# A two-layer block on one Trainium2 core: the second normalisation placed among layer 0's last attention steps, and layer 1's first projections among the coupling net's last steps

## The chip, the core and the metric

The kernel runs on one core of a Trainium2 chip. The metric is the device time of one execution in microseconds, the median of several runs. A core has a matrix engine (TensorE, PE in the rows; PEld are its weight loads), VectorE (DVE), ScalarE (ACT), GpSimd (POOL), and SyncE (SP), which here only issues transfers. Each engine works through its own instructions in program order and waits on semaphores for the others.

## The reference

x is (16, 256, 128) float32, xn its layer norm over the last axis. Two layers are applied, each x = x + attention(xn) * silu(ffn(xn)), with a new norm ahead of each.

```python
x = L0_attn_x
xn = _layernorm(x, axis=-1)
s = _L0_attn_ref(xn, W_qkv, W_out)          # 16 heads of 8, causal window of 32
g = _silu(_L0_ffn_ref(xn, wg, W1, b1, W2, b2))   # top-1 of 8 experts, 128-512-128, capacity, gelu
x = x + s * g
xn = _layernorm(x, axis=-1)
s = _L1_attn_ref(xn, Wq, Wk, Wv, Wo, bo, denom_bias)   # full causal, 16 heads
g = _silu(_L1_ffn_ref(xn, ...))    # the coupling net below
x = x + s * g
```

The coupling net takes the mean of xn over the 256 rows of each sequence through a small net to a gate gf, then repeats three times: out = out + coupling(gf, net(out)) * twist(out), net being 128-128-64-32-1 with gelu and a final sigmoid.

## The kernel before

All four engines have streams written out by hand. The 4096 rows lie as 32 tiles of 128; four tiles are a **chunk** (8 chunks of 512 rows, two sequences each). X holds x, XN the normalised rows, XNT their transposes, SRES layer 0's attention output, G the expert outputs gathered per row, BIG the large shared buffer of SRES, G and later U, UT and the net's tiles.

The stages, in order. **First normalisation** by chunk: VectorE takes statistics (L1179, L1183), GpSimd the inverse root (L495, L498), VectorE normalises (L1193) into the double buffer XNS, TensorE transposes (`turn_rows`, L625), ScalarE copies the transpose to XTS and XNT and the rows to XN, and TensorE makes gate logits from XTS (L633). **Layer 0's windowed attention**, sequences 0 to 7, beside the routing and its scatter. **The experts** (L876, L884). **Windowed attention, sequences 8 to 15** (`windowed(HALF, B)`): one step n per sequence, software-pipelined. VectorE's step is: largest of the first half (L1286), RD (L1275), `turn(n-1, 1)` (L1301), the division of sequence n-2 (L1279), shift (L1293), largest of the second half, `divide(n-1, 0)` (L1268, waits for TensorE's values of n-1), shift, reciprocal, `turn(n, 0)` (L1301). TensorE's is: `project(n-2)` (L666, waits for L1279), `values(n-1)` (L713, L721), scores of the first half of n+1, its successor's projections, scores of the second half (L689, L701, waits for ScalarE's L1004). GpSimd in the meantime gathers the expert rows with 32 indirect transfers (L517), then weights each chunk (L525) and multiplies it with the attention output (L530).

**Second normalisation** (L1420 the gated product, L534 the sum into X, then statistics, inverse root, normalise, transpose with `turn_rows(1, c)`, ScalarE's copy with row sums at L957), chunk after chunk, after the attention has ended. **The coupling net**: two halves p = 0, 1 of four chunks in sets A and B, in the order of `net_steps()`; its rounds k = 0 to 5 run `first` (L908), `second` (L913), `third` (L918), `fourth` (L922) on TensorE, each followed by a Gelu or Tanh on ScalarE (L1141, L1145, L1148, L1154) and the coupling on VectorE (L1458, L1464, L1467); SyncE swaps the halves of each chunk by transfer (L464). All eight chunks are loaded (L1446) ahead of the first round; the means' net (L900, L934, L938) runs in three links beside it. At the end chunks are turned back (`turn`, L929, then L1159, L1160) and gated (L1472). **Layer 1's causal attention** (`causal()`): `qk` (L766), ScalarE's copy (L1046), GpSimd's spreading of keys and queries (L550, L552) and values (L561), then scores (L792) and the exponentials (L1057); 16 steps of six units.

## Time and profile before

| what | us |
|---|---|
| median of 3 runs (631.28 to 635.39) | 632.77 |
| the profiled execution, its time | 633.12 |
| its span in the profile | 631.3 |

| stretch of the span, us | length | TensorE busy | VectorE busy | ScalarE busy | GpSimd busy | granted clock |
|---|---|---|---|---|---|---|
| 0 to 31.4, first normalisation | 31.4 | 20.5 | 19.9 | 14.7 | 12.9 | 1.00 |
| 217.5 to 294.8, windowed attention 8 to 15 | 77.3 | 57.7 | 61.2 | 57.2 | 47.3 | 0.86 |
| 294.8 to 324.1, second normalisation | 29.3 | 9.3 | 24.6 | 11.6 | 22.6 | 0.50 |
| 324.1 to 399.4, coupling net | 75.3 | 70.4 | 58.0 | 55.1 | 0.0 | 0.93 |
| 399.4 to 411.1, to the first exponential of layer 1 | 11.7 | 8.8 | 3.9 | 4.0 | 6.2 | 0.53 |
| 411.1 to 631.3, causal attention | 220.2 | 186.5 | 188.6 | 170.2 | 125.0 | 0.97 |

The granted clock is a share of TensorE's 2.4 GHz: 1.00 is the upper of its two levels, 0.50 the lower (1.2 GHz), and a stretch between them had both. A stage whose four engines are all partly idle is bound by the chain that runs through them, not by a sum of one engine's work.

### The profile page before, as it was taken

How to read it: one execution, taken by the hardware profiler on the slowest of the kernel's cores; microseconds unless marked ns; L12 is line 12 of the kernel's file. 1: busy time of each engine (PE TensorE's matmuls, PEld its weight loads, DVE VectorE, ACT ScalarE, POOL GpSimd, SP SyncE). 2: the span in 40 equal slices, each digit the busy share in tenths (PEclk: the TensorE clock that was granted, in tenths of full speed). 3: DMA queues.
4: the chain of work that ended last, by engine and by line, in shares of the span. 5: the costliest groups of instructions: out<-in, count | busy, mean ns of one | idle time of the engine just before them, and what ended most of it. 6: DMA issues, size and time to landing. Idle time of an engine off the chain costs nothing.

```text
span 631.3 us, 19827 instructions
## 1 busy us (share of the span) xinstructions
PE 506.7 (80%) x8000; PEld 347.3 (55%) x8000; DVE 440.2 (70%) x854; ACT 410.5 (65%) x1170; POOL 245.4 (39%) x258
## 2 busy tenths in 40 slices
PE   3969875888889778862378999679999999899872
PEld 3957664676777666652232223446665666556641
DVE  6688996121121279975957988498999999999980
ACT  3678993334224599953356778497888878888860
POOL 4337710000000177842820000353666666756623
PEclk9989997899999979976558999599999999999987
DMA  9511120034223122000034540000000000000000
GB/s 258 159 52 54 57 90 3 0 99 132 78 77 100 31 54 57 22 2 1 1 80 96 124 91 10 1 3 2 11 11 10 8 17 8 8 8 15 13 10 25
DMA packets 27419, 29.63 MB, mean 47 GB/s; under 512 B 4833, under 2 KB 19170, under 8 KB 27362
## 3 DMA queue, kind: packets, MB, share of 16 engines
q1 hardware_dynamic: 25314, 24.64, 14.7%
q0 software_dynamic: 2048, 4.20, 2.4%
q8 instruction: 40, 0.66, 0.5%
q14 instruction: 17, 0.14, 0.1%
HBM read 12.84 MB, written 9.70 MB: 36 GB/s over the span
## 4 chain that ended last, share of the span: by engine, by line
PE 54%; DVE 24%; issue 11%; ACT 7%; POOL 2%; DMA 1%; DVEq 0%; POOLq 0%; ACTq 0%
PE ps L815 11%; PE ps L884 7%; PE ps L792 6%; DVE BIG L1346 4%; DVE MX L1335 4%; PE ps L908 4%; PE ps L876 4%; PE ps L713 3%; ACT BIG L1115 3%; DVE BIG L1301 3%; PE ps L721 2%; PE ps L666 2%; DVE MX L1286 2%; PE ps L918 2%; PE ps L922 2%
## 5 line engine op out<-in xcount | busy, mean ns | idle before, releaser
L1057 ACT ACTIVATE PRS<-ps,MX 128x32 f32<-128x32 f32 (+5 forms) x384 | 103.5, 433 | 16.2 <-DVE MX L1335 16.2
L1335 DVE TENSOR_REDUCE MX<-ps 128x4 f32<-128x512 f32 (+7 forms) x128 | 92.0, 738 | 22.6 <-PE ps L798 22.5
L792 PE MATMUL ps<-kz,qy 64*128 64x384 f32 (+7 forms) x512 | 86.0, 449 | 5.6 <-ACT PRS L1057 2.7
L517 POOL DMA_INDIRECT BIG<-y_rows,SLOT x32 | 30.3, 947 | 145.4 <-DMA y_rows<-GATES 135.9
L1115 ACT ACTIVATE BIG<-ps,b 128x336 f32<-128x336 f32 x64 | 32.8, 541 | 56.1 <-PE ps L876 54.3
L815 PE MATMUL ps<-BIG,Vbd 128*32 128x256 f32 (+7 forms) x1024 | 55.3, 294 | 16.3 <-DVE BIG L1346 16.3
L1398 DVE TENSOR_TENSOR GATES<-ps,b 112x384 f32<-112x384 f32 x16 | 8.9, 558 | 82.7 <-PE ps L884 82.7
L1346 DVE STREAM_TRANSPOSE BIG<-PRS 128x512 f32<-128x512 f32 (+2 forms) x96 | 61.2, 664 | 0.2 <-ACT PRS L1057 0.2
L1057 ACT ACTIVATE XNS<-ps,MX 128x256 f32<-128x256 f32 (+1 forms) x128 | 47.9, 526 | 15.7 <-DVE MX L1335 15.7
L792 PEld LDWEIGHTS ps<-kz,qy 64*128 64x128 f32 x512 | 41.6, 190 | 23.0 <-issue 16.7
L550 POOL TENSOR_TENSOR kz<-qkT,cf 128x512 f32<-128x512 f32 x16 | 16.6, 1040 | 95.9 <-ACT qkT L1046 95.9
L815 PE MATMUL ps<-BIG,cf 128*32 128x256 f32 (+7 forms) x1024 | 52.2, 289 | 0.0
L884 PE MATMUL ps<-BIG 128*112 128x128 f32 x384 | 43.9, 274 | 6.1 <-ACT BIG L1115 6.1
L884 PEld LDWEIGHTS ps<-BIG 128*112 128x112 f32 x384 | 42.3, 177 | 10.3 <-issue 5.3
L815 PEld LDWEIGHTS ps<-BIG,Vbd 128*32 128x32 f32 x1024 | 26.9, 110 | 37.2 <-issue 17.3
L1286 DVE TENSOR_REDUCE MX<-ps 128x16 f32<-128x1024 f32 x32 | 38.5, 1203 | 9.5 <-PE ps L701 9.4
L876 PE MATMUL ps<-BIG 128*128 128x336 f32 x128 | 39.4, 461 | 4.0 <-DVE BIG L1393 2.3
L625 PE MATMUL ps<-cf,XNS 128*128 128x128 f32 x64 | 17.7, 432 | 30.4 <-DVE XNS L1193 30.4
L508 POOL DMA_INDIRECT xin_rows<-XN,SLOT x32 | 31.4, 981 | 25.6 <-DVE SLOT L1257 16.2
L1002 ACT ACTIVATE PRS<-ps,MX 128x32 f32<-128x32 f32 (+1 forms) x128 | 28.1, 305 | 19.5 <-DVE PRS L1293 19.1
L561 POOL TENSOR_TENSOR Vbd<-GATES,cf 128x1024 f32<-128x1024 f32 x16 | 34.1, 2130 | 12.1 <-ACT GATES L1065 12.1
L701 PE MATMUL ps<-kz,qy 64*128 64x128 f32 (+1 forms) x512 | 36.7, 287 | 1.5 <-ACT qy L984 1.4
(160 smaller groups left out, 1155.8 us busy)
## 6 DMA issues: line engine op xcount, KB each, us to landing
BIG<-BIG SPq DMA_DIRECT2D x48, 128.0 KB, 2.3
BIG<-in_L_ffn_W_dram SPq DMA_DIRECT2D x16, 256.0 KB, 3.7
xin_rows<-zeros SPq DMA_DIRECT2D x1, 2688.0 KB
BIG<-xin_rows SPq DMA_DIRECT2D x8, 336.0 KB, 5.1
y_rows<-GATES SPq DMA_DIRECT2D x8, 336.0 KB, 2.9
X<-in_L_attn_x_dram SPq DMA_DIRECT2D x4, 512.0 KB, 7.5
out_dram<-OB SPq DMA_DIRECT2D x16, 128.0 KB, 1.8
b<-in_L_ffn_b_dram SPq DMA_DIRECT2D x1, 512.0 KB, 4.6
```

What stands on the lines that cost most here:

```text
L508: pool.indirect_dma_start(xin_rows, bass.IndirectOffsetOnAxis(SLOT[:, t:t + 1], 0), XN[:, t, :], None, bounds_check=TRASH - 1, oob_is_err= ...
L561: pool.tensor_tensor(Vbd[:, par, :, :].rearrange("p k (g h d) -> p (k g) h d", h=HG, d=HD), VS[:, par, :].rearrange("p (k d) -> p k d", d= ...
L701: last = pe.matmul(both, q, kz[r:r + 64, par, :, k0:k0 + kn], start=False, stop=True, skip_group_check=True, tile_position=(r, 0))
L792: pe.matmul(both, q, kz[r:r + 64, par, :, 0:kn], start=(at == 0), stop=False, skip_group_check=True, tile_position=(r, 0))
L815: last = pe.matmul(psO[32 * g:32 * g + 32, part * S + q0:part * S + S], w, PT1[:, par, g, kb, q0:S], start=first and part == 0, stop=True, ...
L876: pe.matmul(PS[1 + (k % 4) // 2][:, k % 2, 0:C2], W1s[:, par, P * f:P * f + P], EBT[:, par, C2 * h:C2 * h + C2], start=True, stop=True).th ...
L884: t = pe.matmul(PS[3][0:ER, h, D * i:D * i + D], HT[:, f, at:at + ER], W2s[:, par, f, :], start=(f == 0), stop=(f == FC - 1))
L1057: last = act.activation(PR1[slot][:, to:to + kn], PS[slot][:, i, src:src + kn], ACT.Exp, bias=MX1[:, slot, j, i, g:g + 1])
L1115: act.activation(HT[:, f, C2 * h:C2 * h + C2], PS[1 + (k % 4) // 2][:, k % 2, 0:C2], ACT.Gelu, bias=b1[:, ds(FC * e + f, 1)]).then_inc(moe ...
L1286: dve.tensor_reduce(MX[:, u, :], PS[u][:, :, :].rearrange("p g (j k) -> p (g j) k", k=64), AX.X, ALU.max, negate=True).then_inc(A.largest_ ...
L1335: a = dve.tensor_reduce(MX1[:, slot, j, :, :], PS[slot][:, :, at:at + 2 * kn].rearrange("p i (g k) -> p i g k", g=2), AX.X, ALU.max, negat ...
L1346: a = dve.transpose(PT1[:, par, :, 0:j + 1, 32 * j:32 * j + 32], PR1[slot][:, 2 * at:2 * at + 4 * kn].rearrange("p (g k q) -> p g k q", g= ...
```

## The change

It leaves what is computed as it is and moves it.

- The second normalisation of chunks 0 to 4 runs inside the windowed attention's steps 9 to 15: tanh on ScalarE in step c+9 into XN (not into its own buffer), gated product on VectorE in step c+10, statistics one step later, normalise two steps later; GpSimd's gathers are issued by chunk between its other work. Chunks 5, 6 and 7 are finished inside the net's first rounds. Statistics buffers are per chunk now. The eight windowed steps are written out (`unrolled`), not looped.
- The net begins with the chunks that are ready: half 1 loads set B in round 1, and the means' net runs in two parts, 12 sequences and 4.
- The constants for the net are made ahead of the windowed attention.
- Layer 1's `qk(0)`, its copy and its spreading on GpSimd run inside the net's last steps, the waits on the net's gates are replaced by waits on its last copies (`t5`), and the exponential of the bias comes after the net.
- In the first normalisation VectorE writes XN directly, TensorE starts a chunk's transposes after two of its four tiles, logits are read from XNT, and ScalarE makes one copy per chunk instead of three.

```diff
 def net_steps():
...
-    starts = "0load0A 0load1A 1load0A 1load1A 0load0B 0load1B 1load0B 1load1B 0first0 0first1 1first0 0second 1first1 0third 0fourth0 0fourth1"
+    starts = "0load0A 0load1A 1load0A 1load1A 0load0B 0load1B 0first0 0first1 1first0 0second 1first1 0third 0fourth0 0fourth1"
...
+    late = goes.replace("0second", "0second 1load0B 1load1B")
     for k in range(end + 1):
-        for word in (starts if k == 0 else ends if k == end else goes).split():
+        for word in (starts if k == 0 else late if k == 1 else ends if k == end else goes).split():
...
+            fetch(0)
+            fetch(1)
+            for c in (0, 1, 2):
+                fetch(c + 2)
+                weigh(c)
+                product(c)
+            add_gated(0)
+            fetch(5)
+            weigh(3)
+            product(3)
+            add_gated(1)
+            inverse_root(1, 0)
+            fetch(6)
+            weigh(4)
+            product(4)
+            add_gated(2)
+            inverse_root(1, 1)
+            fetch(7)
+            weigh(5)
+            add_gated(3)
+            inverse_root(1, 2)
+            product(5)
+            weigh(6)
+            add_gated(4)
+            inverse_root(1, 3)
+            weigh(7)
+            product(6)
+            add_gated(5)
+            inverse_root(1, 4)
+            inverse_root(1, 5)
+            add_gated(6)
+            inverse_root(1, 6)
+            product(7)
+            add_gated(7)
+            inverse_root(1, 7)
...
+                    widen(n, par)
+                    expand(n, par)
                     for p in (0, 1):
                         pool.wait_ge(ffn[p]["gate"], CHUNKS // 2)
-                    widen(n, par)
-                    expand(n, par)
...
                 for t in range(CT):
-                    last = pe.transpose(PS[0][:, par, P * t:P * t + P], XNS[:, par, t, :], const["ident"])
+                    if t % 2 == 0:
+                        pe.wait_ge(m["half"], 2 * c + t // 2 + 1)
+                    last = pe.transpose(PS[0][:, par, P * t:P * t + P], XN[:, CT * c + t, :], const["ident"])
+                last.then_inc(m["turned"], 1)
...
-                pe.wait_ge(m["staged"], c + 1)
+                pe.wait_ge(m["cols"], c + 1)
...
-                    last = pe.matmul(PS[1][:, par, 8 * t:8 * t + 8], XTS[:, par, P * t:P * t + P], wg[:, :],
+                    last = pe.matmul(PS[1][:, par, 8 * t:8 * t + 8], XNT[:, CW * c + P * t:CW * c + P * t + P], wg[:, :],
...
                         values(n - 1, 1 - par)
+                    if not left and begin:
+                        pe.wait_ge(A.probs_made, A.U * n + 1)
+                        turn_new(0)
+                        turn_new(1)
                     if not left:
                         project(A, w_out0, n - 1, 1 - par)
                         values(n, par)
+                    if not left and begin:
+                        turn_new(2)
+                        turn_new(3)
+                        pe.wait_ge(norm[1]["cols"], 1)
+                        turn_new(4)
+                    if not left:
                         project(A, w_out0, n, par)
...
+                if begin:
+                    unrolled(begin, end, step)
...
                     for u in range(A.U):
+                        if age == 0 and u == 1:
+                            pe.wait_ge(ffn[1]["t5"], CHUNKS // 2)
                         scores(n, par, u)
...
+                if early == "qk":
+                    pe.wait_ge(ffn[0]["t5"], CHUNKS // 2)
+                    qk(0, 0)
+                elif early == "v":
+                    v(0, 0)
+                else:
+                    each_late(pe, step)
...
+                if (step, p, k, s) == ("first", 0, 0, 1):
+                    pe.wait_ge(norm[1]["cols"], 2)
+                    turn_new(5)
+                if (step, p, k) == ("second", 0, 0):
...
+                    mean_second(0)
+                if (step, p, k) == ("third", 0, 0):
+                    mean_third(0)
+                if (step, p, k, s) == ("fourth", 0, 0, 1):
+                    pe.wait_ge(norm[1]["cols"], 4)
+                    turn_new(6)
+                if (step, p, k) == ("second", 0, 1):
+                    pe.wait_ge(ffn[1]["g3"], 1)
+                    turn_new(7)
...
+                if (step, p, k, s) == ("turn", 1, 0, 1):
+                    causal("qk")
+                if (step, p, k, s) == ("turn", 1, 1, 1):
+                    causal("v")
+
+            causal("")
...
-                if i == 0:
-                    after(act, m["logits"], c - 1)
-                    act.activation(XTS[:, par, :], PS[0][:, par, :], ACT.Copy).then_inc(m["staged"], 1)
...
-                if i == 0:
-                    act.activation(XN[:, CT * c:CT * c + CT, :], XNS[:, par, :, :], ACT.Copy).then_inc(m["kept"], 1)
+                act.activation(XNT[:, CW * c:CW * c + CW], PS[0][:, par, :], ACT.Copy).then_inc(m["cols"], 1)
+
+            def keep_new(c):
+                m, (i, half) = norm[1], TURN_AT[c]
+                act.wait_ge(m["turned"], c + 1)
+                for b in (0, 1):
+                    a = act.activation(XNT[:, CW * c + S * b:CW * c + S * b + S], PS[i][:, half, S * b:S * b + S], ACT.Copy,
+                                       accum_out=CTX[:, 2 * c + b:2 * c + b + 1])
+                a.then_inc(m["cols"], 1)
+
+            def tanh_of(c):
+                act.wait_ge(norm[1]["weighted"], c + 1)
+                act.activation(XN[:, CT * c:CT * c + CT, :], G[:, CT * c:CT * c + CT, :], ACT.Tanh).then_inc(norm[1]["tanh"], 1)
...
                     probs(n, par, 1)
+                    if begin and n >= HALF + 1:
+                        tanh_of(n - HALF - 1)
+                    if not left and begin:
+                        keep_new(0)
+                        keep_new(1)
                     if not left:
                         keep(n - 1, 1 - par)
+                    if not left and begin:
+                        tanh_of(7)
+                        keep_new(2)
+                        keep_new(3)
+                        keep_new(4)
+                    if not left:
                         keep(n, par)
...
+                if early == "qk":
+                    take_qk(0, 0)
+                else:
+                    act.wait_ge(second_in, 16 * N_SECOND)
+                    act.activation(ebias[:, :], ebias[:, :], ACT.Exp).then_inc(bias_made, 1)
+                    act.wait_ge(bias_made, 1)
+                    each_late(act, step)
...
+                if (step, p, k, s) == ("turn", 1, 1, 0):
+                    causal("qk")
...
-                a.then_inc(m["rows"], 1)
+                    if i == 0 and t % 2:
+                        a.then_inc(m["half"], 1)
+                if i == 1:
+                    a.then_inc(m["rows"], 1)
...
                     turn(n, par, 0)
+                    c = n - HALF - 2
+                    if begin and c >= 0:
+                        if c >= 2:
+                            normalise(1, c - 2)
+                        gate(c)
+                        if c >= 1:
+                            statistics(1, c - 1)
                     if not left:
                         divide(A, n - 1, 1 - par, 2)
                         turn(n, par, 1)
                         divide(A, n - 1, 1 - par, 3)
+                    if not left and begin:
+                        statistics(1, 5)
+                        normalise(1, 4)
+                    if not left:
                         for part in range(4):
...
-            windowed(HALF, B)
...
-            dve.wait_ge(L0.out_taken, B)
...
-            dve.wait_ge(norm[1]["cols"], CHUNKS)
+            windowed(HALF, B)
...
+                    dve.wait_ge(norm[1]["cols"], first_chunk + s + 1)
                     dve.tensor_copy(U[:, first_chunk + s, :], XNT[:, c0:c0 + CW]).then_inc(f["state"], 1)
...
+                if (step, p, k, s) == ("load", 0, 0, 1):
+                    normalise(1, 5)
+                if (step, p, k, s) == ("load", 1, 0, 1):
+                    gate(6)
+                if (step, p, k, s) == ("load", 0, 1, 0):
+                    statistics(1, 6)
+                    gate(7)
+                if (step, p, k, s) == ("load", 0, 1, 1):
+                    normalise(1, 6)
+                    statistics(1, 7)
+                if (step, p, k) == ("second", 0, 0):
+                    normalise(1, 7)
```

VectorE, windowed attention, from the middle of step 14 on (DT is `divide(n-1, 0)`, the last BIG of a step `turn(n, 0)`, MX<-ps the next step's largest). Before:

```order
L1268 STREAM_TRANSPOSE DT<-ps 128x256 [waits a0_pv_made]
L1293 TENSOR_TENSOR PRS<-ps,MX 128x4x192 [waits a0_largest_found]
L1272 RECIPROCAL RC<-DT 128x32 [waits a0_divided]
L1301 STREAM_TRANSPOSE BIG<-PRS 128x4x224 [waits a0_pv_made,a0_probs_made]
L1286 TENSOR_REDUCE MX<-ps 128x16 [waits a0_scores_made]
L1275 STREAM_TRANSPOSE RD<-RC 128x256 [waits a0_divided]
```

and now:

```order
L1412 STREAM_TRANSPOSE DT<-ps 128x256 [waits a0_pv_made]
L1437 TENSOR_TENSOR PRS<-ps,MX 128x4x192 [waits a0_largest_found]
L1416 RECIPROCAL RC<-DT 128x32 [waits a0_divided]
L1445 STREAM_TRANSPOSE BIG<-PRS 128x4x224 [waits a0_pv_made,a0_probs_made]
L1326 TENSOR_SCALAR XN<-X,MV,RS 128x128 [waits n1_scale]
L1326 TENSOR_SCALAR XN<-X,MV,RS 128x128 x3
L1338 SCALAR_TENSOR_TENSOR XN<-XN,BIG 128x512 [waits n1_product,n1_tanh]
L1315 BN_STATS ST<-X 128x6 [waits n1_added]
L1315 BN_STATS ST<-X 128x6 x3
L1319 BN_AGGR MV<-ST 128x2 [waits n1_summed]
L1319 BN_AGGR MV<-ST 128x2 x3
L1430 TENSOR_REDUCE MX<-ps 128x16 [waits a0_scores_made]
```

Between `turn(n, 0)` and the next step's first reduction stand now the normalise of chunk c-2, the gated product of chunk c and the statistics of chunk c-1.

GpSimd, the gathers and what follows them (DMA rows are single indirect transfers, x4 is a chunk). Before, all gathers stand ahead of all arithmetic:

```order
L517 DMA BIG<-y_rows,SLOT 128x128 [waits m_y_stored1,m_y_stored0]
L517 DMA BIG<-y_rows,SLOT 128x128 x31
L525 TENSOR_TENSOR BIG<-BIG,PROB 128x512 [waits gathered0]
L530 TENSOR_TENSOR BIG<-BIG 128x512 [waits a0_out_taken,n1_weighted]
L525 TENSOR_TENSOR BIG<-BIG,PROB 128x512 [waits gathered1]
L530 TENSOR_TENSOR BIG<-BIG 128x512 [waits a0_out_taken,n1_weighted]
```

and now, one chunk's turn in the middle of the attention:

```order
L505 TENSOR_SCALAR VE<-MV 128x4 [waits n1_stats]
L507 TENSOR_TENSOR RS<-VE,powc 128x4 [waits n1_shifted]
L526 DMA BIG<-y_rows,SLOT 128x128 x4
L532 TENSOR_TENSOR BIG<-BIG,PROB 128x512 [waits gathered4]
L539 TENSOR_TENSOR BIG<-BIG 128x512 [waits a0_out_taken,n1_weighted]
L544 TENSOR_TENSOR X<-X,XN 128x512 [waits n1_gated]
L505 TENSOR_SCALAR VE<-MV 128x4 [waits n1_stats]
L507 TENSOR_TENSOR RS<-VE,powc 128x4 [waits n1_shifted]
L526 DMA BIG<-y_rows,SLOT 128x128 x4
```

What was one block of 32 transfers is cut into fours, and the sum into X, the inverse root and the product of three different chunks stand between them.

TensorE at the end of the net (cf,BIG is a `turn`, xT,w_qkv 128x256 is `qk`, w_qkv,xT 32x32 is `v`, kz,qy are layer 1's scores). Before:

```order
L929 MATMUL ps<-cf,BIG 128x128 [waits f1_t5,f1_state]
L929 MATMUL ps<-cf,BIG 128x128 x3
L929 MATMUL ps<-cf,BIG 128x128 [waits f1_t5,f1_state]
L929 MATMUL ps<-cf,BIG 128x128 x3
L766 MATMUL ps<-xT,w_qkv 128x256 [waits a1_x_staged,f0_gate]
L766 MATMUL ps<-xT,w_qkv 128x256
L776 MATMUL ps<-w_qkv,xT 32x32 [waits a1_k_ready]
L776 MATMUL ps<-w_qkv,xT 32x32 x31
L792 MATMUL ps<-kz,qy 128x256 [waits a1_q_ready,f1_gate]
```

and now:

```order
L1013 MATMUL ps<-cf,BIG 128x128 [waits f1_state]
L1013 MATMUL ps<-cf,BIG 128x128 x3
L830 MATMUL ps<-xT,w_qkv 128x256 [waits a1_x_staged,f0_t5]
L830 MATMUL ps<-xT,w_qkv 128x256
L1013 MATMUL ps<-cf,BIG 128x128 [waits f1_t5,f1_state]
L1013 MATMUL ps<-cf,BIG 128x128 x3
L1013 MATMUL ps<-cf,BIG 128x128 [waits f1_t5,f1_state]
L1013 MATMUL ps<-cf,BIG 128x128 x3
L840 MATMUL ps<-w_qkv,xT 32x32 [waits a1_k_ready]
L840 MATMUL ps<-w_qkv,xT 32x32 x31
L856 MATMUL ps<-kz,qy 128x256 [waits a1_q_ready]
```

`qk` moved ahead of the last two turns and `v` behind them, and the scores wait for `a1_q_ready` alone and no longer for `f1_gate`.

## Rows read from the trace of the kernel before

**Rows 1.** DVE in layer 0's attention, timeline: start us, us, what [idle before]

```profile
272.94 0.45 DVE L1268 STREAM_TRANSPOSE DT<-ps 128x256 f32<-128x256 f32 x1 [0.64 <-PE ps L721]
...
274.41 1.05 DVE L1301 STREAM_TRANSPOSE BIG<-PRS 128x896 f32<-128x896 f32 x1
```

**Rows 2.** PE in the same step and the next, timeline

```profile
270.35 0.71 PE L666 MATMUL ps<-w_out,oT 128*128 128x128 f32 x4 [0.84 <-DVE oT L1279]
...
271.86 1.00 PE L721 MATMUL ps<-BIG,cf 128*32 128x256 f32 x24
...
276.27 0.39 PE L689 MATMUL ps<-maskw,ident 64*128 64x512 bf16 x2 [2.18 <-ACT PRS L1004]
...
278.40 1.22 PE L666 MATMUL ps<-w_out,oT 128*128 128x128 f32 x4 [0.63 <-DVE oT L1279]
...
281.18 1.81 PE L721 MATMUL ps<-BIG,cf 128*32 128x256 f32 x24
```

**Rows 3.** second normalisation, chain of waits in order of time: start us, us, what

```profile
303.66 0.60 DVE GATES L1420
...
305.45 1.00 DVE XNS L1193 x4
306.46 0.60 DVE GATES L1420
```

**Rows 4.** PE, last matmuls of layer 0's attention, timeline

```profile
293.55 0.71 PE L666 MATMUL ps<-w_out,oT 128*128 128x128 f32 x4 [1.91 <-DVE oT L1279]
```

**Rows 5.** POOL by lines: count | busy us, mean ns | idle before

```profile
L517 POOL DMA_INDIRECT BIG<-y_rows,SLOT x32 | 30.3, 947 | 145.4 <-DMA y_rows<-GATES 135.9 <-issue 9.4
L530 POOL TENSOR_TENSOR BIG<-BIG 128x512 f32<-128x512 f32 x7 | 8.9, 1278 | 8.9 <-ACT BIG L1009 8.4
L525 POOL TENSOR_TENSOR BIG<-BIG,PROB 128x512 f32<-128x512 f32 x8 | 8.3, 1043 | 0.0
...
L534 POOL TENSOR_TENSOR X<-X,GATES 128x512 f32<-128x512 f32 x8 | 10.4, 1311 | 1.7 <-DVE GATES L1420 1.7
L498 POOL TENSOR_TENSOR RS<-VE,powc 128x4 f32<-128x4 f32 x8 | 8.3, 1035 | 0.7
```

**Rows 6.** PE by stretches: start:end, us, PE busy, granted clock

```profile
276.30:283.00 6.70, 6.05 (x110) 0.57 0.01 2
411.50:413.00 1.50, 0.01 (x2) 1.00 0.00 0
```

**Rows 7.** PE: first matmul of the coupling net, and of its second round

```profile
324.13 2.08 PE L908 MATMUL ps<-BIG,cn_w 128*128 128x512 f32 x2
...
335.48 2.05 PE L908 MATMUL ps<-BIG,cn_w 128*128 128x512 f32 x2 [0.86 <-ACT BIG L1154]
```

**Rows 8.** the coupling net: us, busy of PE, PEld, DVE, ACT, POOL, granted clock

```profile
324.10:399.40 75.30, 70.39 (x205) 20.97 (x204) 57.95 (x111) 55.13 (x90) 0.00 (x0) 0.93 0.39 84
```

**Rows 9.** end of the net, start of causal attention: timelines of PE, ACT, POOL

```profile
394.12 0.65 PE L929 MATMUL ps<-cf,BIG 128*128 128x128 f32 x4
...
399.52 2.07 PE L766 MATMUL ps<-xT,w_qkv 128*128 128x256 f32 x4
...
405.50 1.54 PE L792 MATMUL ps<-kz,qy 64*128 64x256 f32 x8 [2.07 <-POOL qy L552]
...
409.80 1.28 ACT L1057 ACT_TABLE_LOAD   x1
...
402.46 1.04 POOL L550 TENSOR_TENSOR kz<-qkT,cf 128x512 f32<-128x512 f32 x1 [81.49 <-ACT qkT L1046]
403.46 1.89 POOL L552 TENSOR_TENSOR qy<-qkT,cf 128x1024 f32<-128x1024 f32 x1
```

**Rows 10.** PE timeline of the first normalisation

```profile
11.63 1.11 PE L625 MATMUL ps<-cf,XNS 128*128 128x128 f32 x4 [1.02 <-DVE XNS L1193]
...
24.58 1.10 PE L625 MATMUL ps<-cf,XNS 128*128 128x128 f32 x4
...
27.04 1.09 PE L625 MATMUL ps<-cf,XNS 128*128 128x128 f32 x4
```

254 lines of the change are left out of this document (133 added, 121 removed).

## Prediction, made before the changed kernel had run

> **What bounds the kernel now.** I read the page first, then the busy time by stretches, then the chain of waits, and last the timelines around the two edges of the change. The stretches show which stages are full: the coupling net is a TensorE stage (busy 70.4 of 75.3 us [rows 8]), the causal attention is full on VectorE and TensorE, and the second normalisation and the 11.7 us between the net and the first exponential of layer 1 are full on nothing. There the chain decides. In the second normalisation it goes round VectorE: gated product, statistics, normalise, and the next gated product comes 306.46 - 303.66 = 2.80 us after the last [rows 3]. From the end of the attention's last matmul (293.55 + 0.71 = 294.3 [rows 4]) to the net's first (324.13 [rows 7]) TensorE, which bounds the next stage, has nothing but eight groups of transposes: 29.8 us. That is what the change goes for.
>
> In the windowed attention the chain goes round VectorE and TensorE. VectorE's division releases TensorE's projection and values, these release the next reduction of VectorE. The reader should see two waits there: VectorE waits 0.64 us for TensorE's values, in the middle of the step, ahead of DT; TensorE waits 0.84 us for the division [rows 1, 2]. The new VectorE work is put behind the last transposition of a step (the second of [rows 1]), so it lies outside the stretch in which VectorE waits and is hidden by nothing.
>
> **First normalisation: 0.9 us less.** TensorE is nearly full there. Six chunk periods from 11.63 to 27.04 take 15.4 us, where an unstalled one takes 27.04 - 24.58 = 2.46 [rows 10], so stalls on VectorE's rows are 15.4 - 14.8 = 0.6 us; starting after two of four tiles is about half of a normalise (1.00 us [rows 3]) earlier for the first transposes, but VectorE's constants now come behind the first normalise and take part of that back. I take 0.9, bounds 0 and 1.5. ScalarE's dropped copies are worth nothing: TensorE's work covers them.
>
> **Windowed attention: 17.4 us more.** A full set (normalise, gated product, statistics) costs VectorE the 2.80 us of the chain. Step 10 gets a gated product (0.60), step 11 that and statistics (305.45 - 303.66 = 1.8), steps 12 to 15 a full set each: 0.6 + 1.8 + 4 x 2.8 = 13.6 us [rows 3]. What is put behind step 15 (statistics of 5, normalise of 4, 2.2 us) lies in VectorE's wait for the last values. ScalarE's tanh stands behind its last exponential of a step, where it now waits for VectorE longer than before, so it costs nothing.
>
> GpSimd must keep pace, since statistics wait for its sum into X and normalise for its root. Its step is four gathers at 0.947 us and 0.30 between them (9.4/31), 5.0 us, then 1.04 + 1.28 + 1.31 + 1.04 = 4.67 for weight, product, sum and root, about 10 us with the small add [rows 5], against VectorE's 8.05 + 2.80 = 10.85. (8.05 is the distance of the two projections in rows 2, 278.40 - 270.35.) It keeps up, with under 1 us to spare; following both queues from the first gather I find one wait, of 0.4 us, at the first root in step 12. Queued behind a late root would be the rest of VectorE's step, and behind that TensorE's projection and values. I add 0.4; bounds 0 and 2.
>
> The clock is the term that I am least sure of. TensorE's wait before the projection grows from 0.84 to 0.84 + 2.80 = 3.64 us. The trace shows that a gap of 2.18 us was followed, within 1 us of work, by the lower of the two levels (276.27 and after: granted 0.57 in the stretch 276.30 to 283.00, upper level before), and that 1.50 us kept the upper one [rows 2, 6]. A burst at the lower level is dear at one place: from the projection's start to the end of the values it took 281.18 + 1.81 - 278.40 = 4.6 us, and 271.86 + 1.00 - 270.35 = 2.5 at the upper level, and VectorE waits for it: 2.1 us [rows 2]. Steps 12, 13 and 14 can newly lose this (step 15 and the drain ran at the lower level already). Where the drop falls late in the burst only a part is lost, so I take 1.1 a step, 3.4 us; bounds 0 and 6.3. The Trainium skill, "TensorE: Matmul & The Clock Gate", section on HAM oscillation, tells of a kernel whose every burst behind a wait starts at the lower clock; by that rule all three steps pay in full, 6.3 instead of 3.4. The trace half agrees: this wait is longer than one that cost the clock, but it has no such burst in a steady step.
>
> 13.6 + 0.4 + 3.4 = 17.4.
>
> **From the attention's end to the net's start: 29.1 us less.** The last projection ended at 294.3. Five groups of transposes come in around it; two lie in TensorE's wait for the division, three follow the values and run beside VectorE's last division. I give 0.7 us for them. The net's first matmul then follows at 294.3 + 0.7 = 295.0 instead of 324.1, before the shift of 17.4: at 312.4, so 11.7 us earlier, both terms together.
>
> **Net: 3.4 us more.** TensorE bounds it, so each added matmul counts: transposes of chunks 5, 6, 7 at 0.65 [rows 9] are 1.95; the means' net in two parts adds three tiny matmuls, for which the transposes are an upper bound (0 to 1.9), I take 0.9. In round 0, 335.48 - 324.13 = 11.35 us long [rows 7], VectorE has now 2 x 2.80 us for chunks 6 and 7 and waits for GpSimd's product of chunk 7, which waits for the last output. TensorE's round 1 starts on ScalarE's tanh, not on VectorE, and needs chunk 5 only for its second matmul; I give 0.55 for waits. ScalarE's Gelu table is now loaded behind the net's first matmul, 1.28 us [rows 9] beside the next three groups of TensorE. VectorE is busy 58 of 75 us in the net [rows 8] and can take in 5.6 us over the rounds. Bounds 1.5 and 7.5.
>
> **Net to layer 1: 4.7 us less.** Before, from `qk` (399.52) to the first exponential (409.80 + 1.28 = 411.1) 11.6 us pass [rows 9]: `qk`, copy, GpSimd's two spreads (1.04 + 1.89, TensorE waits 2.07 for them), scores, the next `qk` and copy, table. Now `qk` lies among the last turns, its copy (0.6) behind the last turn but one, so the spreads start at about 399.7 instead of 402.46, 2.8 us, and the table load comes before the first maximum is there, 1.3; with a `qk` at the upper level for one part, 4.7. Bounds 2.5 (only one of the two) and 5.9.
>
> **Sum.** -0.9 - 11.7 + 3.4 - 4.7 = -13.9 us. Against its own execution (span 631.3, 1.8 outside, 633.1) that is 619.2; the median is 0.4 lower, so **619**.
>
> **The rivals.**
> The clock stays up: nothing of the 3.4 is paid, 615.5. For it: two waits of 1.5 us cost nothing. Against: 2.18 us did.
> The clock is down in every burst from step 12 on, into the net's opening and the hand-over: 2.9 more in the steps, about 1.5 more behind them (`qk` and scores at the lower level), 623.5.
> The late chunks stall the net: TensorE waits in rounds 0 and 1 for rows or columns of chunks 5 to 7, since product 7, gated product, sum, statistics, root and normalise form one chain of about 7 us over two engines. Net at its bound, 4.1 more: 623; with half a clock 627.
> No gain: VectorE's work is only moved from one full place to another and TensorE pays the clock at every step and in the net: 627 to 634. Against it: the old stage left TensorE idle, and what is put into the net does not extend the chain of a stage that TensorE bounds.
> Slower than before: GpSimd falls behind. Its 10 us step is queued in order, so gathers that take 2.5 us each instead of 1.25 make a step of 15 us, 4.1 over VectorE's 10.85, in five steps 20 us: 639. It decides from a gather of about 2.2 us on. For it: GpSimd's operations now meet VectorE's gated products and normalises. Against: all 32 gathers took 0.95 us beside VectorE's work. The Trainium skill, "GPSIMD Engine Reference", Key points, says that GpSimd shares its SBUF interfaces with VectorE and contends with VectorE instructions of two SBUF inputs; by it the gated products could slow GpSimd. In rows 3 and 5 the two met in the old stage at 1.31 us for a sum, so the trace shows no such price.
>
> **How the numbers follow.** Forecast 0.45; clock stays up 0.18; clock down everywhere 0.17; stalled net 0.12; no gain 0.04; slower 0.04. With every term at its good bound the time is 632.8 - 1.5 - 15.5 + 1.5 - 5.9 = 611; with 1 in 10 left out above, 627. The range 612 to 627 leaves out no more than 2 in 10. About 1% is what a measurement of this kernel can tell from no change; 626.4 is 1% faster. Faster: 0.45 + 0.18 + 0.17 + most of 0.12, 0.89; same 0.07; slower 0.04.
>
> **What would show it.** Right, if the changed profile has VectorE's steps 12 to 14 at 10.9 us plus up to 2; the net's first matmul at about 311; round 0 at 12 to 14 us; the net's last turn about 9 us earlier than now; and the first exponential within 8 us of it. The clock term is wrong if TensorE's projections in steps 12 to 14 all take 0.71 or all 1.22. GpSimd's term is wrong if VectorE's normalise waits for RS in more than one step. The forecast as a whole fails if the net's first matmul comes after 318, or if TensorE is idle for over 4 us in the net's first two rounds.

## The result, and the profile after

| | before | after |
|---|---|---|
| median us | 632.77 | 626.87 (626.21 to 629.03, 5 runs) |
| profiled execution, its time and span | 633.12, 631.3 | 629.03, 627.2 |
| ratio of the times | | 0.9918, 95% interval 0.9892 to 0.9944 |

The changed kernel is 0.8% faster; 619 was forecast, 2.2% faster. By the prediction's own border of 1% (626.4) that is still on the side of no change, to which it had given 0.07. The profiled execution of after is the slowest of its five, so the stages below account for 4.1 us of span; the medians differ by 5.9. Medians here and below are over all executions of a kernel; experiments 11 and 15 had one in a slower state each, without which they are 629.79 and 624.55.

The span is cut at three marks that both kernels have: VectorE's first reduction of the second windowed attention, the net's first matmul, and the four matmuls of the first layer in which round 2 of the net ends and round 3 begins (356.21 before, 354.80 after).

| part of the span | before | after | forecast | measured |
|---|---|---|---|---|
| start to the windowed attention 8 to 15 | 217.53 | 217.26 | -0.9 | -0.3 |
| attention and second normalisation, to the net's first matmul | 106.60 | 96.83 | -11.7 | -9.8 |
| net, rounds 0 to 2 | 32.08 | 40.71 | +3.4 | +8.6 |
| round 3 to the end: net's end, hand-over, causal attention | 275.09 | 272.40 | -4.7 | -2.7 |
| sum | 631.3 | 627.2 | -13.9 | -4.1 |

Every part moved the way it was forecast, but each saving was smaller and the one cost larger. More than half of the 9.8 us that are missing (13.9 less 4.1) lie in the net's first three rounds. Timeline of VectorE after, steps 12 to 15 (start us, us, what, and in brackets the idle time before it):

```profile
253.44 1.19 DVE L1430 TENSOR_REDUCE MX<-ps 128x16 f32<-128x1024 f32 x1
...
260.66 0.45 DVE L1412 STREAM_TRANSPOSE DT<-ps 128x256 f32<-128x256 f32 x1 [2.24 <-PE ps L772]
...
263.10 1.07 DVE L1326 TENSOR_SCALAR XN<-X,MV,RS 128x128 f32<-128x128 f32 x4
...
265.89 1.19 DVE L1430 TENSOR_REDUCE MX<-ps 128x16 f32<-128x1024 f32 x1
...
273.56 0.45 DVE L1412 STREAM_TRANSPOSE DT<-ps 128x256 f32<-128x256 f32 x1 [2.71 <-issue]
...
276.01 1.76 DVE L1326 TENSOR_SCALAR XN<-X,MV,RS 128x128 f32<-128x128 f32 x4
...
279.48 1.19 DVE L1430 TENSOR_REDUCE MX<-ps 128x16 f32<-128x1024 f32 x1
...
287.16 0.45 DVE L1412 STREAM_TRANSPOSE DT<-ps 128x256 f32<-128x256 f32 x1 [2.71 <-PE ps L772]
...
292.39 1.19 DVE L1430 TENSOR_REDUCE MX<-ps 128x16 f32<-128x1024 f32 x1
...
300.07 0.45 DVE L1412 STREAM_TRANSPOSE DT<-ps 128x256 f32<-128x256 f32 x1 [2.70 <-PE ps L772]
```

The steps (distance of the first reductions 253.44, 265.89, 279.48, 292.39) are 12.45, 13.59 and 12.91 us long, not 10.85. The set costs what was forecast (the gap from 263.10 to 265.89 is 2.79 us), but ahead of DT VectorE waits 2.24 and three times 2.7 us where it waited 0.64 [rows 1], and one normalise takes 1.76 instead of 1.07. TensorE after, the same steps, the attention's end and the net's start:

```profile
256.48 1.04 PE L717 MATMUL ps<-w_out,oT 128*128 128x128 f32 x4 [2.61 <-DVE oT L1423]
...
268.92 1.22 PE L717 MATMUL ps<-w_out,oT 128*128 128x128 f32 x4 [3.64 <-DVE oT L1423]
...
282.51 1.22 PE L717 MATMUL ps<-w_out,oT 128*128 128x128 f32 x4 [4.32 <-DVE oT L1423]
...
295.42 1.22 PE L717 MATMUL ps<-w_out,oT 128*128 128x128 f32 x4 [2.89 <-DVE oT L1423]
...
307.20 1.22 PE L717 MATMUL ps<-w_out,oT 128*128 128x128 f32 x4 [5.64 <-DVE oT L1423]
...
314.09 1.88 PE L988 MATMUL ps<-BIG,cn_w 128*128 128x512 f32 x4
```

All four projections of steps 12 to 15 run at or into the lower level (1.04 and 1.22 against 0.71), behind waits of 2.6 to 4.3 us; [rows 2] had one such burst. The net's first matmul comes at 314.09, where 324.13 stood [rows 7].

The net's opening, by stretches: its ends, its length, then the busy time (and number of instructions) of PE, PEld, DVE, ACT and POOL, the granted clock, DMA share, GB/s. First rounds 0 and 1 before (round 2 was 10.09 us at clock 1.00), then rounds 0, 1 and 2 after, and a stretch in the last two:

```profile
324.13:335.48 11.35, 9.71 (x22) 3.10 (x23) 4.72 (x15) 6.32 (x12) 0.00 (x0) 0.80 0.85 184
335.48:346.12 10.64, 10.64 (x27) 2.55 (x27) 8.08 (x16) 6.38 (x10) 0.00 (x0) 0.85 0.24 50
```
```profile
314.09:326.02 11.93, 8.85 (x34) 3.93 (x33) 7.93 (x30) 8.24 (x21) 5.26 (x5) 0.96 0.62 133
326.02:340.27 14.25, 12.89 (x36) 3.58 (x35) 13.97 (x34) 8.49 (x20) 2.17 (x4) 0.86 0.38 81
340.27:354.80 14.53, 14.53 (x32) 3.90 (x31) 7.90 (x18) 7.48 (x12) 0.00 (x0) 0.70 0.31 67
338.40:348.70 10.30, 10.30 (x16) 2.65 (x15) 7.47 (x17) 3.71 (x7) 0.00 (x0) 0.51 0.61 132
```

The last row is the thing to see: 10.3 us at the lower level with TensorE busy throughout. Round 0 is nearly as forecast (11.9 against 12 to 14), but round 1 takes 14.3 instead of 10.6 and round 2 14.5 instead of 10.1. What stands around it, after, on TensorE, VectorE and GpSimd:

```profile
325.14 1.08 PE L676 MATMUL ps<-cf,XN 128*128 128x128 f32 x4 [2.07 <-DVE XN L1326]
...
336.17 1.13 PE L988 MATMUL ps<-BIG,cn_w 128*128 128x512 f32 x2 [1.36 <-DVE BIG L1583]
...
340.27 2.08 PE L988 MATMUL ps<-BIG,cn_w 128*128 128x512 f32 x2
```
```profile
317.94 0.87 DVE L1315 BATCH_NORM_STATS2 ST<-X 128x6 f32<-128x128 f32 x4 [1.16 <-POOL X L544]
...
322.00 0.69 DVE L1338 SCALAR_TENSOR_TENSOR XN<-XN,BIG 128x512 f32<-128x512 f32 x1 [2.78 <-POOL BIG L539]
...
322.94 2.05 DVE L1326 TENSOR_SCALAR XN<-X,MV,RS 128x128 f32<-128x128 f32 x4
...
335.70 0.75 DVE L1583 COPY BIG<-XNT 128x512 f32<-128x512 f32 x2
```
```profile
316.52 1.38 POOL L544 TENSOR_TENSOR X<-X,XN 128x512 f32<-128x512 f32 x1 [6.76 <-DVE XN L1338]
...
320.63 1.26 POOL L539 TENSOR_TENSOR BIG<-BIG 128x512 f32<-128x512 f32 x1
322.77 1.38 POOL L544 TENSOR_TENSOR X<-X,XN 128x512 f32<-128x512 f32 x1 [0.88 <-DVE XN L1338]
```

VectorE stands still 1.16 us for GpSimd's sum of chunk 6 and 2.78 us for its product of chunk 7, which is queued behind the inverse root of chunk 6. So the rows of chunk 6 come late (TensorE waits 2.07), and VectorE's own queue is full from there: busy 14.0 of 14.3 us in round 1. Behind this wait TensorE is at the lower level for a first, short time (the transposes at 325.14 take 1.08 us, those of chunk 7 at the upper level 0.66). It waits once more, 1.36 us, for the loads of half 1 (335.70), and 2 us later it drops to the lower level for the 10.3 us.

### The profile page after: what moved, and what is told of

It reads as the page before. It is cut to its first block, busy times and chain, and to the rows that moved or that the text cites. A ratio compares the mean times of both kernels' runs of the same rounds, so it can differ in the third digit from the quotient of the medians.

```text
span 627.2 us, 19724 instructions
## 1 busy us (share of the span) xinstructions
PE 511.4 (82%) x8006; PEld 351.2 (56%) x8006; DVE 444.8 (71%) x857; ACT 402.5 (64%) x1157; POOL 246.7 (39%) x258
## 4 chain that ended last, share of the span: by engine, by line
PE 53%; DVE 27%; issue 10%; ACT 6%; POOL 2%; DMA 1%; DVEq 0%; POOLq 0%; ACTq 0%
PE ps L879 11%; PE ps L952 7%; PE ps L856 7%; DVE MX L1493 5%; DVE BIG L1504 5%; PE ps L944 4%; DVE BIG L1445 4%; PE ps L988 3%; PE ps L764 3%; ACT BIG L1234 3%; PE ps L772 3%; DVE MX L1430 2%; PE ps L717 2%; PE ps L684 2%; PE ps L1006 2%
## 5 line engine op out<-in xcount | busy, mean ns | idle before, releaser
L856 PEld LDWEIGHTS ps<-kz,qy 64*128 64x128 f32 x512 | 41.7, 191 | 22.3 <-issue 15.0
L952 PEld LDWEIGHTS ps<-BIG 128*112 128x112 f32 x384 | 42.3, 177 | 10.3 <-issue 5.3
L717 PE MATMUL ps<-w_out,oT 128*128 128x128 f32 x64 | 14.3, 357 | 32.7 <-DVE oT L1423 32.7
L752 PEld LDWEIGHTS ps<-kz,qy 64*128 64x128 f32 x512 | 36.8, 205 | 2.9 <-ACT qy L1085 1.9
```

The costliest lines, as they stand in the source:

```text
L752: last = pe.matmul(both, q, kz[r:r + 64, par, :, k0:k0 + kn], start=False, stop=True, skip_group_check=True, tile_position=(r, 0))
L856: pe.matmul(both, q, kz[r:r + 64, par, :, 0:kn], start=(at == 0), stop=False, skip_group_check=True, tile_position=(r, 0))
L952: t = pe.matmul(PS[3][0:ER, h, D * i:D * i + D], HT[:, f, at:at + ER], W2s[:, par, f, :], start=(f == 0), stop=(f == FC - 1))
```

## The experiments

Every run is cut at the same marks. This table has the median, the ratio to the kernel before with its interval, and the three marks' distances in the one profiled execution of each (A: attention and second normalisation; N: net's rounds 0 to 2; R: the rest). Executions of one kernel can differ by more than the stages do: the ten of experiment 10 took 624.66 to 631.45 us at granted clocks of 0.919 to 0.946, the four of experiment 9 only 609.19 to 610.90. So A, N and R tell what happened in one execution. R alone, in the fourteen profiles whose code is the changed kernel's from round 3 on (after, 1 to 6 and 8 to 14), lies between 271.37 and 272.73.

| run | median us | ratio | A | N | R |
|---|---|---|---|---|---|
| before | 632.77 | | 106.60 | 32.08 | 275.09 |
| after | 626.87 | 0.9918 [0.9892, 0.9944] | 96.83 | 40.71 | 272.40 |
| 1 set ahead of DT | 618.83 | 0.9798 [0.9752, 0.9845] | 89.12 | 35.91 | 271.58 |
| 2 TensorE busy in its waits | 616.87 | 0.9753 [0.9704, 0.9801] | 88.77 | 35.91 | 272.09 |
| 3 late chunks earlier | 621.18 | 0.9798 [0.9770, 0.9827] | 96.93 | 35.46 | 271.44 |
| 4 late chunks light | 620.92 | 0.9824 [0.9794, 0.9855] | 96.63 | 35.29 | 271.43 |
| 5 first net wait filled | 627.49 | 0.9924 [0.9903, 0.9946] | 96.69 | 40.76 | 272.39 |
| 6 = 2 + 3 + drain filled | 614.20 | 0.9710 [0.9680, 0.9740] | 86.51 | 37.06 | 272.51 |
| 7 hand-over undone | 628.71 | 0.9927 [0.9890, 0.9965] | 94.71 | 39.10 | 274.45 |
| 8 = 1 + 3 + GpSimd's order | 611.39 | 0.9683 [0.9643, 0.9723] | 88.58 | 32.27 | 272.24 |
| 9 = 6 + round 1 filled | 610.02 | 0.9650 [0.9629, 0.9671] | 87.31 | 32.28 | 271.55 |
| 10 after, 1.5 us delay | 627.35 | 0.9922 [0.9892, 0.9953] | 99.23 | 35.90 | 272.06 |
| 11 after, 3.0 us delay | 629.84 | 0.9944 [0.9913, 0.9975] | 95.93 | 40.75 | 272.36 |
| 12 = 8 + drain filled | 611.25 | 0.9651 [0.9620, 0.9682] | 86.72 | 35.46 | 271.37 |
| 13 = 12 + round 1 filled | 610.44 | 0.9659 [0.9594, 0.9724] | 86.69 | 32.27 | 272.73 |
| 14 = 9, GpSimd's sum apart | 611.76 | 0.9678 [0.9655, 0.9701] | 87.26 | 35.96 | 271.55 |
| 15 after, gates deferred | 625.81 | 0.9909 [0.9874, 0.9945] | 95.55 | 35.90 | 270.70 |
| 16 = 9, gates deferred | 609.13 | 0.9625 [0.9606, 0.9645] | 88.72 | 33.80 | 272.48 |

### The windowed steps: what is the 2 us wait ahead of DT?

**Experiment 2** gives TensorE something to do in its wait: four matmuls whose result nothing reads.

```diff
                     scores(n, par, 1)
+                    if begin and n >= HALF + 3:
+                        for i in range(4):
+                            pe.matmul(PS[3][:, 0, 256:512], const["ident"], cf[:, 0:256], start=True, stop=True)
                     if age == 2:
                         project(A, w_out0, n - 2, par)
```

> The changed kernel with one addition: in windowed steps 11 to 15 TensorE runs four matmuls of 128x256 fp32 (about 2.1 us at the upper level, results not read by anyone) behind the scores of the second half, in its wait for the division. Theory (clock): projection and values stay at the upper level (0.71 and 2.1 us instead of 1.22 and 3.4), VectorE's wait ahead of DT goes back to 0.64 in steps 12 to 15: 6 to 8 us less than the changed kernel, about 620 us. Rival (VectorE's or GpSimd's contention sets the step, the clock is only a symptom): step length stays at 12.4 to 13.6 us, 627. Rival (the gap is not what lowers the clock): projections still take 1.22 us, 627 or slightly more.

TensorE, then VectorE, in step 13:

```profile
263.16 2.00 PE L799 MATMUL ps<-cf 128*128 128x256 f32 x8
266.87 0.71 PE L717 MATMUL ps<-w_out,oT 128*128 128x128 f32 x4 [1.72 <-DVE oT L1426]
```
```profile
263.84 1.19 DVE L1433 TENSOR_REDUCE MX<-ps 128x16 f32<-128x1024 f32 x1
...
269.46 0.45 DVE L1415 STREAM_TRANSPOSE DT<-ps 128x256 f32<-128x256 f32 x1 [0.65 <-PE ps L772]
...
274.69 1.19 DVE L1433 TENSOR_REDUCE MX<-ps 128x16 f32<-128x1024 f32 x1
```

Projections take 0.71 us, the wait is 0.65, and the last three steps are 10.84, 10.85 and 10.84 us long: the prediction's 10.85 without any clock loss. The time is 10 us below the changed kernel, more than the 6 to 8 expected; part A gave 8.1, and N 4.8, to which the experiments on the net come back. So the clock, and not contention or GpSimd, made the wait ahead of DT.

**Experiment 1** takes the loss off the path in another way: the set is moved into the wait.

```diff
                     largest(n, par, 1)
+                    c = n - HALF - 2
+                    if begin and c >= 0:
+                        if c >= 2:
+                            normalise(1, c - 2)
+                        gate(c)
+                        if c >= 1:
+                            statistics(1, c - 1)
                     if age:
                         divide(A, n - 1, 1 - par, 0)
...
                     turn(n, par, 0)
-                    c = n - HALF - 2
...
```

> The changed kernel with one edit: in the eight windowed steps VectorE's set for the second normalisation (normalise, gated product, statistics) stands ahead of DT (the division's first transposition) instead of behind the first transposition to BIG. Nothing is left out. Theory (clock and place): in steps 12 to 15 of the changed kernel VectorE waits 2.24, 2.71, 2.71 and 2.70 us ahead of DT, because TensorE's projection and values run at the lower clock level after a gap of 2.6 to 4.3 us (4.6 us instead of 2.5). With the set in that wait the lower level costs nothing: steps of 10.2 us instead of 12.4 to 13.6, steps 10 and 11 shorter by 0.6, in all 9 to 11 us less than the changed kernel, about 617 us. Rival (GpSimd or ScalarE sets the pace): GpSimd's step is 10.0 us long, so normalise and statistics would wait for it, and steps stay at 11.5 or more: 3 us less at most, 624. Rival (no effect of place): VectorE's waits move to the reduction or to the second transposition, step length unchanged, 627.

The gain is 8 us, a little under the first theory's 9 to 11; in the profiled execution, the fastest of its four (615.56), A is 7.7 lower and N, whose code is untouched, 4.8. Steps 11 to 14 are 11.39, 11.48, 10.18 and 10.67 us long: projections of 1.22 us still occur (258.42 and 290.75) but VectorE no longer waits ahead of DT. Steps 11 and 12 hold waits for GpSimd, the first rival in part: statistics waited 1.16 us for its sum, normalise 1.28 us for its root. Step 11 is even longer than the changed kernel's 9.83, as its gated product also took 1.74 us instead of 0.65, beside GpSimd's product.

```profile
251.78 0.87 DVE L1315 BATCH_NORM_STATS2 ST<-X 128x6 f32<-128x128 f32 x4 [1.16 <-POOL X L544]
...
261.64 1.33 DVE L1326 TENSOR_SCALAR XN<-X,MV,RS 128x128 f32<-128x128 f32 x4 [1.28 <-POOL RS L507]
```

### The net's opening: queue, work or clock?

**Experiment 3** starts the late chunks' chain earlier; **experiment 4** leaves order alone and leaves out three of the four tiles in VectorE's late statistics and normalises, so its output is not the reference's.

```diff
             add_gated(6)
-            inverse_root(1, 6)
             product(7)
+            inverse_root(1, 6)
             add_gated(7)
...
                         normalise(1, 4)
+                        gate(6)
...
                 if (step, p, k, s) == ("load", 1, 0, 1):
-                    gate(6)
-                if (step, p, k, s) == ("load", 0, 1, 0):
                     statistics(1, 6)
                     gate(7)
```

> The changed kernel with the order of the late chunks' work changed, nothing left out: gated product 6 stands behind normalise 4 (in VectorE's wait for the last values), gated product 7 right behind statistics 6 ahead of the last two loads, and GpSimd's product 7 ahead of its inverse root 6. Theory (queue): in the changed kernel VectorE stands still for 1.16 and 2.78 us for GpSimd between the loads and round 0's end, so normalise 6 comes late, TensorE waits 2.07 us for it, and round 1 starts with a backlog and runs into the lower clock level for 10 us. With the chain started earlier round 0 takes 10 to 10.5 us instead of 11.9 and rounds 1 and 2 lose 3 us less: 4 to 5 us less than the changed kernel, about 622.5. Rival (work): VectorE's added work itself fills round 1 (15.8 busy of 16.8 us), so only the 2 us of TensorE's wait can come back, and part of them is lost again: 0 to 1.5 us less, 626.

```diff
             def statistics(i, c):
...
-                for t in range(CT):
+                tiles = range(1) if i == 1 and c >= 6 else range(CT)
+                for t in tiles:
...
             def normalise(i, c):
...
-                for t in range(CT):
+                for t in range(1) if i == 1 and c >= 5 else range(CT):
```

> The changed kernel with work left out in the net's opening: statistics of chunks 6 and 7 and normalise of chunks 5, 6 and 7 handle one of their four tiles, so VectorE has about 4.3 us less there; order, waits, GpSimd's and TensorE's work are as in the changed kernel, and the output is not the reference's. Theory (queue): the two waits for GpSimd stay, so round 0 stays near 11 us (normalise 6 ends 1.5 us earlier, and TensorE waits about 0.6 instead of 2.07), and rounds 1 and 2 give back part: 2 to 3 us less than the changed kernel. Theory (work): VectorE is no longer full in round 1, TensorE waits nowhere in rounds 1 and 2, its clock stays up: 5 us less or more, 622 or below.

Both take 5.3 us out of N. With all its work in a better order the opening takes 35.5 us, with 3.8 us less work in the old order 35.3. So the amount of work was not what bounded it: a better order with all of it brings as much. TensorE's idle time in the opening falls from 4.4 to 2.1 and 2.0 us; the other 3 us are clock. That part can't be put down to the order: experiments 1, 2 and 10, with the opening's code and its two waits unchanged, reached 35.9 as well. Neither 3 nor 4 got to 32: a wait in round 1 is left in both (0.84 and 0.68 us), and behind it a stretch of about 7 us at the lower level.

**Experiment 5** fills TensorE's waits in the changed kernel's opening.

```diff
                     pe.wait_ge(norm[1]["cols"], 4)
+                    for i in range(3):
+                        pe.matmul(PS[1][:, 1, 256:512], const["ident"], cf[:, 0:256], start=True, stop=True)
                     turn_new(6)
...
                 if (step, p, k) == ("third", 0, 1):
+                    pe.wait_ge(norm[1]["cols"], 8)
+                    for i in range(2):
+                        pe.matmul(PS[1][:, 1, 256:512], const["ident"], cf[:, 0:256], start=True, stop=True)
                     mean_first(1)
```

> The changed kernel with one addition: in the net's opening TensorE runs three matmuls of 128x256 fp32 (results not read by anyone) ahead of its wait for the rows of chunk 6, and two ahead of the means' second part in round 1, which lie in its waits of 2.07 and 1.36 us. Theory (waits cost the clock): in the changed kernel the lower level stands from 338.4 to 348.7 us because of the waits ahead of it; with them filled the stretch is gone, the part from the net's first matmul to round 3 falls from 40.7 to about 36 us, about 622. Rival (something else lowers the clock there, or any filled wait is replaced by real delay): the low stretch stays, 627 or up to 1 us more.

The first wait (2.07 us) was filled but for 0.50 us, and N is still 40.76: the short drop behind it is gone, and the second wait grew. That one was not filled, as the two matmuls ran before it began and 1.75 us of it were left. The long low stretch belongs to the second wait alone, if to one.

**Experiments 6 and 9** test that. Six joins 2 and 3 and fills TensorE's wait in the drain, the part behind step 15 in which the last two sequences are finished; nine adds to six only the second piece:

```diff
                         turn_new(1)
+                    if not left and begin:
+                        for i in range(8):
+                            pe.matmul(psQK[:, 0:256], const["ident"], cf[:, 0:256], start=True, stop=True)
                     if not left:
                         project(A, w_out0, n - 1, 1 - par)
...
                 if step == "first":
+                    if (p, k, s) == (1, 1, 0):
+                        pe.wait_ge(f["t4"], 1)
+                        for i in range(2):
+                            pe.matmul(PS[0][:, 0, 0:256], const["ident"], cf[:, 0:256], start=True, stop=True)
                     pe.wait_ge(f["state"], state_before(k, s))
```

> The changed kernel with the additions of the second and the order of the third experiment (four matmuls in TensorE's wait in steps 11 to 15; gated product 6, gated product 7 and GpSimd's product 7 earlier), and eight further matmuls of 128x256 fp32 in TensorE's wait of 6 us ahead of the last projection but one. Nothing is left out. If the causes add up: windowed steps of 10.85 us, the last values at the upper level (2 us less), round 0 at 10 us and no low stretch in rounds 1 and 2: from the 616.9 of the second experiment 3 to 5 us less, about 613. If the net's low stretch is a matter of phase only: it may come back as in the third experiment (335 to 342 us), then about 616.

> The sixth experiment with one addition: two matmuls of 128x256 fp32 (1.0 us at the upper level, results not read by anyone) in TensorE's wait of 0.85 us in round 1, ahead of the first layer of chunk 6 (in the sixth experiment that wait was followed by about 10 us at the lower level, 924 to 935 tenths of it in rounds 1 and 2, while TensorE was busy throughout). Theory (that wait is what the lower level follows): the low stretch is gone, net's first matmul to round 3 takes 32.5 us instead of 37.1, about 610. Rival (so small a wait can't matter, the level falls for what stood before it, or by where the moment falls): the low stretch stays, 614 to 615.

Experiment 6, TensorE's wait in round 1 and a stretch behind it; then the whole opening of experiment 9:

```profile
321.36 1.13 PE L994 MATMUL ps<-BIG,cn_w 128*128 128x512 f32 x2 [0.85 <-DVE BIG L1590]
```
```profile
323.90:333.50 9.60, 9.60 (x14) 2.33 (x13) 7.20 (x16) 3.40 (x7) 0.00 (x0) 0.50 0.62 132
```
```profile
303.57:335.85 32.28, 31.00 (x103) 10.37 (x101) 29.11 (x78) 24.37 (x54) 7.20 (x8) 1.00 0.53 115
```

A wait of 0.85 us, filled with 1.0 us of useless matmuls, was worth 4.8 us (N 37.06 to 32.28), and the time fell by 4.2 us, to 610.0. With no wait in round 1 and the upper level throughout, the changed net's opening is only 0.2 us longer than before, the three added transposes, three small matmuls and a filler of about 1 us included; the opening before had clocks of 0.80 and 0.85 in its first two rounds, which the prediction had not set against it.

**Experiments 10 and 11** ask whether the size of a wait decides. They delay the second windowed attention (eleven with `range(6)`) and leave all else.

```diff
             pe.wait_ge(moe["y"], 2 * EXPERTS)
+            for i in range(3):
+                pe.matmul(PS[2][:, 1, 0:256], const["ident"], cf[:, 0:256], start=True, stop=True)
             windowed(HALF, B)
```

> The changed kernel with a delay and nothing else: three matmuls of 128x256 fp32 (1.5 us, results not read by anyone) on TensorE ahead of the second windowed attention. Theory (the moment decides): the same waits in steps 11 to 15 and in the net's opening fall at another moment, so some of them lose or win their clock: the net's opening takes 36 instead of 40.7 us, or steps change by 1 to 2 us, and the time differs from 627 + 1.5 by up to 5 us to the lower side. Rival (the size of a wait alone decides): all stretches stay as they are, 628.5.

> As the tenth, with six matmuls (3.0 us). Theory (the moment decides): another picture again, or the old one back; rival: 630.

```profile
328.10 0.63 PE L676 MATMUL ps<-cf,XN 128*128 128x128 f32 x4 [1.95 <-DVE XN L1328]
...
339.11 1.12 PE L990 MATMUL ps<-BIG,cn_w 128*128 128x512 f32 x2 [1.29 <-DVE BIG L1585]
```
```profile
317.04:352.94 35.90, 31.54 (x99) 9.98 (x97) 29.62 (x79) 24.70 (x55) 7.42 (x9) 0.95 0.48 103
```

In ten almost the same two waits (1.95 and 1.29 us) stand in the opening as in after (2.07 and 1.36), and the long low stretch is not there: N is 35.90, 4.8 less. In exchange A is 2.4 longer, so the time is unchanged: step 11 took 11.43 us instead of 9.83, with a wait of 2.23 us ahead of DT, and step 12 14.47 instead of 12.45, with a normalise of 2.62 us beside GpSimd's weight and product. In eleven the opening is 40.75 again. So the size of a wait does not decide alone; the moment at which it falls, or what TensorE did before, must count too, and these runs don't part the two. In the profiles a wait of 0.31 to 1.75 us in round 1 was followed by a low stretch of some 7 to 10 us in after and in 3, 4, 5, 6, 7, 11, 12 and 14, and by none in 1, 2, 8 and 10; without that wait (9, 13, 15, 16) none came there. In 15 a low stretch of some 7 us came earlier, with the wait of 2.08 us at the end of round 0, and N is 35.90. In 16 the level fell for some 3 us at the end of round 0, behind waits of 0.46 and 0.28 us that cost 9 and 13 nothing.

### The two together, and GpSimd beside VectorE

**Experiment 8** is 1 and 3 with GpSimd's order changed, as here, for every chunk. **Experiment 12** adds the drain's fillers of six (seven of them), **experiment 13** to that the two of round 1.

```diff
             fetch(5)
+            inverse_root(1, 0)
+            add_gated(1)
             weigh(3)
             product(3)
-            add_gated(1)
-            inverse_root(1, 0)
             fetch(6)
```

> The changed kernel with the edit of the first experiment (VectorE's set ahead of DT), the order of the third in the net's opening, and GpSimd's order changed so that sum and inverse root come right behind the gathers of a chunk, ahead of weight and product. Nothing is left out. Theory: the first experiment's steps of 11.4 and 11.5 us held waits for GpSimd of 1.16 and 1.28 us; with these gone steps 11 to 15 take 10.2 us, 2.5 us less, and the net's opening 1 to 2 us less: 614 to 615. Rival (VectorE's operations slow down beside GpSimd's, wherever they stand): gated product and normalise take 1.3 to 1.7 us each instead of 0.7 and 1.07, steps stay at 10.7 to 11.4: 618.

> The eighth experiment with seven matmuls of 128x256 fp32 (3.5 us at the upper level, results not read by anyone) in TensorE's wait of 5.2 us ahead of the last projection but one. Nothing is left out. Theory (clock): the last projection but one and its values take 2.6 instead of 4.6 us and the transposes of chunks 2 to 4 run in 1.6 instead of 2.05, so the net starts 1.5 to 2 us earlier: about 609.5. Rival (VectorE's work in the drain is what sets its length): 611.4 as before.

> The twelfth experiment with the two matmuls of the ninth in round 1 (TensorE's wait there is 0.85 us; in the twelfth a low stretch of 8 us followed it and the net's opening took 35.5 us). Nothing is left out. Theory (the wait in round 1 costs the clock): opening 32.3 us, 3 us less than the twelfth, about 608. Rival: the low stretch comes elsewhere or stays, 611. If the two ways of dealing with the windowed steps (set ahead of DT; matmuls in the wait) are worth the same, this is within 1 us of the ninth's 610.0 less nothing; if the place is worth more, below it.

In eight steps 11 to 14 take 10.05, 11.96, 10.60 and 10.11 us: the waits for GpSimd are gone, but the rival holds in part. The gated product of step 11 takes 1.64 us, the normalises of steps 12 and 13 take 2.95 and 1.59; that of step 12 runs beside GpSimd's weight and product. VectorE, then GpSimd:

```profile
256.69 2.95 DVE L1331 TENSOR_SCALAR XN<-X,MV,RS 128x128 f32<-128x128 f32 x4
```
```profile
256.92 1.04 POOL L532 TENSOR_TENSOR BIG<-BIG,PROB 128x512 f32<-128x512 f32 x1
258.03 1.27 POOL L539 TENSOR_TENSOR BIG<-BIG 128x512 f32<-128x512 f32 x1
```

Twelve did what its theory said of the drain (A 86.72, 1.9 less) and lost it again in the net (N 35.46, a low stretch behind a wait of 0.85 us). Thirteen got that back (N 32.27). Its interval is wide (0.9594 to 0.9724) and holds the medians of 8, 9 and 12: no difference between the two cures of the windowed steps can be seen. Eight is also the one profile in which a wait in round 1 was left (0.73 us) and the opening still took 32.27 us at the upper level.

**Experiment 14** parts two operations that ran side by side in nine.

```diff
+            pool.wait_ge(norm[1]["rows"], 7)
             add_gated(7)
```

> The ninth experiment with one wait more: GpSimd's sum of chunk 7 waits for VectorE's normalise of chunk 6, so that the two no longer run side by side. Nothing is left out. In the ninth normalise 6 took 2.05 us beside that sum and normalise 5 and 7 took 1.11 and 1.10 alone. Theory (VectorE's normalise slows down beside a GpSimd operation of two inputs): normalise 6 takes 1.1 us; GpSimd's sum comes about 1.1 us later, so the time stays within 0.5 us of 610. Rival (chunk 6 is slow for another reason, such as the transfers of the swaps, which run at the same time): it stays at 2.05 us.

VectorE's normalise of chunk 6 in nine, GpSimd's sum beside it, and the normalise in fourteen, ahead of the sum:

```profile
308.80 2.05 DVE L1336 TENSOR_SCALAR XN<-X,MV,RS 128x128 f32<-128x128 f32 x4 [0.36 <-POOL RS L507]
```
```profile
308.73 1.27 POOL L544 TENSOR_TENSOR X<-X,XN 128x512 f32<-128x512 f32 x1
```
```profile
313.20 1.12 DVE L1337 TENSOR_SCALAR XN<-X,MV,RS 128x128 f32<-128x128 f32 x4 [0.35 <-POOL RS L507]
```

2.05 us become 1.12. The theory holds for the normalise; the swaps' transfers ran in both (DMA share 0.95 and 0.99 beside it). The time does not stay within 0.5 us of 610 as expected: the median is 1.7 us above nine's. In the profiled execution, the slowest with 617.29, a wait of 0.31 us is left in round 1 and N is 35.96.

### The hand-over to layer 1

**Experiment 7** puts the first projections behind the last turn again.

```diff
-                if (step, p, k, s) == ("turn", 1, 0, 1):
-                    causal("qk")
-                if (step, p, k, s) == ("turn", 1, 1, 1):
-                    causal("v")
+            causal("qk")
+            causal("v")
             causal("")
```

> The changed kernel with the hand-over to layer 1 undone: first query and key projection, its copy and the value projection stand behind the last turn again (the waits and the table load stay as changed). Nothing is left out. Prediction's term: 4.7 us, so about 631.5. From the changed trace: the first exponential came 3.9 us earlier than the net's end accounts for, and 1.2 of it were given back in the causal attention: 2.7 to 3.9 us slower than the changed kernel, 629.5 to 631. Rival (GpSimd's spreading bounds the start whatever the order): less than 1 us slower, 627.5.

R is 274.45 instead of 272.40: the hand-over is worth 2.0 us in the trace, or 1.7 to 3.1 against the spread of R in the other profiles. The time, 1.8 us over the changed kernel with overlapping intervals, says no more. The changed kernel, GpSimd and VectorE at the hand-over, and VectorE's same six products before:

```profile
397.86 1.09 POOL L592 TENSOR_TENSOR kz<-qkT,cf 128x512 f32<-128x512 f32 x1 [69.33 <-ACT qkT L1161]
398.91 2.34 POOL L594 TENSOR_TENSOR qy<-qkT,cf 128x1024 f32<-128x1024 f32 x1
```
```profile
396.77 8.17 DVE L1611 SCALAR_TENSOR_TENSOR XN<-BIG 128x512 f32<-128x512 f32 x6
404.86 0.87 DVE L1493 TENSOR_REDUCE MX<-ps 128x4 f32<-128x512 f32 x2
```
```profile
398.18 3.69 DVE L1472 SCALAR_TENSOR_TENSOR XN<-BIG 128x512 f32<-128x512 f32 x6
```

GpSimd's spreads start early, as forecast, but VectorE's last six gated products now stand beside them and take 8.17 us; before they took 3.69. GpSimd's second spread takes 2.34 instead of 1.89 [rows 9]. The first scores are complete at 402.95 and VectorE's reduction starts at 404.86. **Experiment 15** moves the four gated products of half 1 behind the first two reductions, in the changed kernel; **experiment 16** does so in nine.

```diff
                     for u in range(A.U):
                         largest(n, par, u)
+                        if age == 0 and u < 2:
+                            gate_late(late_gates[u])
```

`gate_late` holds the two gated products of one step of the net.

> The changed kernel with one move, nothing left out: VectorE's last four gated products (half 1 of the net) stand behind the first two reductions of layer 1's first sequence instead of ahead of them. Theory (the hand-over is held up by VectorE): in the changed kernel VectorE's last six gated products take 8.17 us beside GpSimd's spreads instead of the 3.69 of the kernel before, and so the first reduction starts at 404.86, 1.9 us after the first scores are complete. With four of them behind, the first exponential comes 1.5 to 1.9 us earlier after the net's last turn, and round 3 to the end of the span takes about 271 instead of 272.4 us: 1 to 2 us less, 625.5. Rival (GpSimd's spreading alone bounds the start, which VectorE's slow products only fill): no change, 627.

> The ninth experiment (TensorE kept busy in its waits, late chunks earlier) with the same move of the last four gated products. Nothing is left out. Theory: 1 to 2 us less than the ninth's 610.0, about 608.5. Rival: 610.

In fifteen the four take 1.28 us a pair, the second spread 1.89, and R is 270.70: 1.7 less than after, 0.7 below the lowest of the other profiles. Counted from ScalarE's last copy of the net, the first reduction starts 2.3 us sooner (4.41 against 6.72), but the first exponential only 0.8 (6.85 against 7.63; 1.5 to 1.9 were expected), as ScalarE's copy of the next `qk` now stands right ahead of it. In both GpSimd's next spread waits for the deferred products; in sixteen R is 272.48, 0.9 more than in nine. The medians (1.1 and 0.9 us lower) lie inside the intervals. What held the first reduction up is shown; a gain in time is not. Sixteen and nine are the fastest versions, 609.1 and 610.0, 3.75% and 3.5% below the kernel before.

## Why the prediction was right and wrong, step by step

The forecast was 619 and the median is 626.87, at the very end of the range of 612 to 627. The direction was right and the parts moved as forecast, but the gain was 0.8% where 2.2% was forecast, 5.9 of 13.8 us by the medians. Two steps of the prediction failed, the clock in the windowed steps and the net, and the hand-over was sized too large.

**First normalisation, -0.9.** TensorE after, timeline of the first normalisation and its end:

```profile
11.55 1.20 PE L668 MATMUL ps<-cf,XN 128*128 128x128 f32 x4 [1.99 <-DVE XN L1326]
...
30.54 2.05 PE L709 MATMUL ps<-xT,w_qkv 128*128 128x256 f32 x4
```

Layer 0's first projection starts at 30.54 instead of 31.20, 0.7 earlier, and TensorE waits 1.99 us for chunk 1's rows where it waited 1.02, as the constants behind the first normalise let expect. At the windowed attention 0.3 are left; the profiles of other runs with the same code up to there reach that mark between 215.05 and 220.73, so this can't be read from one. Plausible in size, too small to confirm.

**Windowed attention, VectorE's 13.6.** Right: experiment 2's steps are 10.84 to 10.85 against 10.85.

**GpSimd, +0.4 for one wait.** No wait of VectorE for a root in any step, so 0. The rival in which it falls behind failed on its gathers, which kept their pace. This is the row of the page, to be read against [rows 5]:

```profile
L526 POOL DMA_INDIRECT BIG<-y_rows,SLOT x32 | 30.8, 963 | 145.1 <-DMA y_rows<-GATES 136.4
```

What the prediction missed is that the two slow each other down the other way round: normalise 1.76 instead of 1.07 in step 13 (0.7 us), 2.05 in the net, 8.17 instead of 3.69 for six gated products at the hand-over. It had asked only whether GpSimd would suffer. The Trainium skill, "SBUF — State Buffer", section "Who interferes with whom", says that a VectorE `tensor_scalar` in a two-port mode, and a VectorE operation with two SBUF inputs beside a GpSimd operation that reads SBUF, contend for one shared pair of ports: whoever comes first holds it for its whole instruction and the other waits. Experiment 14 agrees for the normalise, with 2.05 against 1.12. So does experiment 4, where a normalise of a single tile took 1.29 us beside GpSimd's sum of 1.38, and 0.34 alone.

**Clock in the steps, +3.4.** This step failed: "where the drop falls late in the burst only a part is lost, so I take 1.1 a step". The waits ahead of DT grew by 1.60, 2.07 and 2.07 us, 5.7 in all; only the first drop came late. The prediction had the row for a full loss (2.1) and halved it without one. The Trainium skill, "TensorE: Matmul & The Clock Gate", section on HAM oscillation, tells of a kernel whose every burst behind a wait starts at the lower clock. The rival that the prediction set beside it, a full loss in all three steps, priced them at 6.3, near the 5.7 measured. With 0.7 for the slow normalise and nothing for GpSimd the step lengths are explained; the part A as a whole missed 1.9.

**Net, +3.4.** This step failed, and by most: +8.6, outside its bounds. Its sentences "I give 0.55 for waits" and "VectorE ... can take in 5.6 us over the rounds" took the mean over the net (58 of 75 us) for the first rounds, where VectorE was late and full. TensorE's idle time grew from 1.6 to 4.4 us and its busy time from 30.4 to 36.3. Of these 5.8 us about 3.5 are added work and 2.3 more clock loss; that is an estimate, from 30.1 us busy at the upper level in experiment 8 and from the clocks of 0.80 and 0.85 before, which cost the old opening up to 3.9 us. The rival of the late chunks named the right chain (product 7, gated product, sum, statistics, root, normalise) and priced it at 4.1 over the forecast, where 5.2 were missing. Its own test caught it: TensorE idle for over 4 us in the first two rounds. Of the 8.4 us between after (40.71) and experiment 8 (32.27, the same work in another order, clock 1.00), 2.3 are idle time (4.44 against 2.13) and 6.1 busy time (36.27 against 30.14), which is clock; the low stretch behind the wait in round 1 is 3.2 to 4.8 of these (experiments 12 and 6 against 13 and 9).

**Hand-over, -4.7.** Right mechanism, too large. The first exponential is at 405.77, 8.9 us behind the start of the net's last turn (396.90) and not within 8, and 5.3 earlier than 411.1, of which 1.4 are the net's; so 3.9. At the end of the span 2.7 of them are left, 2.0 against experiment 7. The spreads began early and the table load was off the path, as forecast; the term had no room for VectorE's gated products, which the hand-over put beside the spreads.

Parts of two rivals came true at once. The clock was down "in every burst from step 12 on" (623.5), but not in the net's round 0 (0.96) nor more than before at the hand-over (0.75 from 394 to 406, 0.53 before). And the late chunks stalled the net ("with half a clock 627"). That this 627 lies so near the measured 626.87 is luck, since it left the steps and the hand-over as forecast. In these runs TensorE's clock fell behind its stalls, so to give the two rivals separate chances and price each alone was the mistake behind the range's place.

## What to carry to other kernels

When work is moved into an engine's slack, price what the other engines' waits do to TensorE's clock, not just the waits; a wait of 1 us can cost 5 us of a stage that TensorE bounds, and a few useless matmuls in it, or the moved work put where the loss is waited for anyway, bring it back (together with the late chunks' new order 17 us here, 626.9 to 610.0). Judge slack by the stretch in which the work lands and by when its inputs come, never by the stage's mean. And where GpSimd work is spread out beside VectorE's, list which of VectorE's normalises and two-input operations it will meet, since here they took two to nearly three times their time.

## What was not expected of the hardware

- A low stretch can outlast its cause by far: 9.6 us at the lower level with TensorE busy in all of it, behind a wait of 0.85 us (experiment 6).
- Almost the same waits cost 0 or 5 us: in the profile with a delay of 1.5 us ahead of the attention the net's opening was 4.8 us shorter (experiment 10). What exactly decides it was not found.
- VectorE's normalise took 1.12 us alone, 2.05 and 2.95 beside GpSimd's two-input operations, and six gated products 8.17 instead of 3.69 beside GpSimd's spreads.
